# A selective scan over 256 chunks: one unit of A*dt and exp moves from step 2 to step 8, and the loop body grows from four chunks to fourteen

### What does this kernel compute?

```python
def step(h, inp):
    u_t, dt_t, B_t, C_t = inp
    dA = jnp.exp(dt_t[:, :, None] * A)
    h = dA * h + (dt_t * u_t)[:, :, None] * B_t[:, None, :]
    y_t = jnp.einsum('bds,bs->bd', h, C_t)
    return (h, y_t)
...
x_norm = _layernorm(x, ln1_w, ln1_b)
x1 = x_norm.reshape(bs, n1 * n2, d)
x2 = x_norm.transpose(0, 2, 1, 3).reshape(bs, n1 * n2, d)
xm = _mamba(jnp.concatenate([x1, x2], axis=0), ...)
y = _layernorm(xm, ln2_w, ln2_b)
return x + y1 + y2
```

### What was edited?

`UNROLL` goes from 4 to 14, so the loop over 28 chunks makes two passes instead of seven. A new function names the units of a step: step 2 has none, steps 3 to 7 the unit that the step before had until now, step 8 has two, and all other steps are as they were. TensorE's `arg` and ScalarE's `exps` both go by it.

```diff
-UNROLL = 4
+UNROLL = 14
+
+
+def units_of(k):
+
+    if 2 <= k < 8:
+        return (k + AHEAD - 1,) if k > 2 else ()
+    return (k + AHEAD - 1, k + AHEAD) if k == 8 else (k + AHEAD,)
...
             def step(c, r, k, first, last, bare):
                 outer(c, r, k)
                 add_carry(c, k)
-                arg(c, k + AHEAD)
+                for m in units_of(k):
+                    arg(c, m)
                 if k >= 5:
                     add_states(c, k)
...
                 if k != 4 or bare:
-                    exps(c, k + AHEAD)
+                    for m in units_of(k):
+                        exps(c, m)
...
                     if not drained:
                         set_w(c + 1, 1 - r, 0)
-                        exps(c + 1, 4 + AHEAD)
+                        for m in units_of(4):
+                            exps(c + 1, m)
```

### What did one profiled run look like?

How to read it: one execution, slowest core, us unless ns; L and a number is a source line. 1 busy time by engine, 2 the same in 40 slices (tenths; PEclk the granted TensorE clock), 3 DMA queues, 4 the chain that set the end, 5 groups by cost and what they waited for, 6 DMA issues and landing times.

```text
span 21343.3 us, 1354841 instructions
## 1 busy us (share of the span) xinstructions
PE 17893.5 (84%) x594632; PEld 15671.8 (73%) x594632; DVE 20112.3 (94%) x9234; ACT 14797.4 (69%) x26423; POOL 12167.8 (57%) x21038
## 2 busy tenths in 40 slices
PE   7888888888888888888888888888888888888888
PEld 6777777777777777777777777777777777777777
DVE  7999999999999999999999999999999999999999
ACT  6766776676666767666766667676676666666666
POOL 4555555555555555555555555555555555555555
PEclk8999999999999999999999999999999999999999
DMA  2232323223232322223232222322222232323222
GB/s 78 79 85 80 84 81 84 81 80 85 79 84 80 84 81 83 81 80 84 80 84 80 80 84 80 85 79 83 81 82 83 79 85 80 85 79 84 81 80 83
DMA packets 3602752, 1744.81 MB, mean 82 GB/s; under 512 B 1855057, under 2 KB 3530321, under 8 KB 3596386
## 3 DMA queue, kind: packets, MB, share of 16 engines
q1 hardware_dynamic: 3596386, 1653.43, 27.7%
HBM read 944.59 MB, written 707.79 MB: 77 GB/s over the span
## 4 chain that ended last, share of the span: by engine, by line
PE 26%; SPq 25%; DVE 16%; issue 16%; ACT 6%; DMA 6%; POOL 6%; DVEq 0%; ACTq 0%; POOLq 0%
DVE h L838 16%; SPq L360 8%; PE y_ps L506 8%; PE in_ps L465 7%; SPq L404 5%; PE arg_ps L492 4%; SPq L399 3%; DMA up_d<-u_part 3%; SPq L366 3%; SPq L387 2%; DMA u_diag<-up_d 2%; SPq L381 2%; PE in_ps L478 2%; ACT decay L649 2%; PE fr_ps L536 1%
## 5 line engine op out<-in xcount | busy, mean ns | idle before, releaser
L838 DVE TENSOR_TENSOR_SCAN h<-decay,in_ps 128x1024 f32<-128x1024 f32 x8192 | 19886.3, 2517 | 1111.4 <-PE in_ps L478 1032.0
L649 ACT ACTIVATE decay<-arg_ps 128x1008 f32<-128x1008 f32 x8198 | 9723.6, 1186 | 6360.9 <-PE arg_ps L492 6272.7
L465 PE MATMUL in_ps<-u_diag,b_lhs 128*128 128x64 bf16 x131072 | 5474.4, 197 | 2746.1 <-DVE h L838 2157.9
L465 PEld LDWEIGHTS in_ps<-u_diag,b_lhs 128*128 128x128 bf16 x131072 | 4683.6, 100 | 3773.0 <-DVE h L838 2667.6
L506 PE MATMUL y_ps<-h,w_y 128*32 128x64 f32 x262144 | 5688.4, 236 | 99.0 <-issue 88.9
L506 PEld LDWEIGHTS y_ps<-h,w_y 128*32 128x32 f32 x262144 | 4550.5, 117 | 483.7 <-issue 135.8
L492 PE MATMUL arg_ps<-dt_rhs,a_diag 32*128 32x64 bf16 x131168 | 3478.4, 193 | 451.7 <-ACT first_a L650 342.1
L492 PEld LDWEIGHTS arg_ps<-dt_rhs,a_diag 32*128 32x128 bf16 x131168 | 2471.6, 95 | 773.2 <-ACT first_a L650 488.7
L478 PE MATMUL in_ps<-first_b,ident_b 128*128 128x8 bf16 x49152 | 2468.6, 170 | 0.3 <-issue 0.2
L891 POOL TENSOR_TENSOR first<-first_a,carry 128x64 f32<-128x64 f32 x2016 | 760.3, 377 | 2797.8 <-ACT first_a L650 2460.5
L909 POOL COPY carry<-h 128x64 f32<-128x64 f32 x2048 | 521.8, 255 | 2837.4 <-DVE h L838 2836.3
(11 more groups left out here) (99 smaller groups left out, 16770.2 us busy)
## 6 DMA issues: line engine op xcount, KB each, us to landing
up_d<-u_part SPq DMA_DIRECT2D x2056, 256.0 KB, 3.3
u_diag<-up_d SPq DMA_DIRECT2D x8200, 64.0 KB
dt_rhs<-dt_d SPq DMA_DIRECT2D x4112, 64.0 KB
dt_d<-dt_part SPq DMA_DIRECT2D x1542, 64.0 KB, 2.3
b_lhs<-bp_d SPq DMA_DIRECT2D x514, 128.0 KB, 8.1
xt<-in_x SPq DMA_DIRECT2D x516, 64.0 KB
bp_d<-b_part SPq DMA_DIRECT2D x2056, 16.0 KB, 1.9
res<-in_x SPq DMA_DIRECT2D x256, 64.0 KB, 2.2
```

The costliest lines, as they stand in the source:

```text
L465: nc.tensor.matmul(in_ps[:, k % 2, b, :, n * TB:(n + 1) * TB].rearrange("p j (t z) -> p t j z", z=2), b_lhs[:, r, (k // VU) * TB + n, :], ...
L649: nc.scalar.activation(decay[:, k % NDEC, :, :, 1:TS], arg_ps[:, :, :, 1:TS], ACT.Exp)
L838: nc.vector.tensor_tensor_scan(h[:, g % 2, :, :, u].rearrange("p a t -> p (a t)"), decay[:, k % NDEC, :, :, :].rearrange("p b j t -> p (b ...
```

### What were the times without the change?

| | |
|---|---|
| median of 3 runs | 21369.04 us |
| profiled execution: time, span | 21345.2 us, 21343.3 us |
| VectorE busy | 20112.3 us (94%) |
| scan (L838) | 8192 instructions, 19886.3 us busy |
| idle before scans | 1111.4 us, of it 1032.0 us ended by TensorE's add_carry (L478) |
| TensorE busy | 17893.5 us (84%) |
| ScalarE busy | 14797.4 us (69%) |
| GpSimd busy | 12167.8 us (57%) |
| mean granted clock of TensorE | 0.935 |
| wait before the first scan of a pass of the loop, three in a row (start of the scan) | 2.92 us (9218.98), 3.02 us (9550.69), 2.50 us (9882.23) |

### Faster or slower?

Run time stayed within half a per cent, down by 0.39%.

With the change the kernel takes 21288.28 us (median of 5 runs, 21265.51 to 21298.96) against 21369.04 us: the ratio is 0.9961 with a 95% interval of 0.995 to 0.9973. It is faster by some 80 us, less than half of the 184 us forecast, and inside the range given.

A forecast was written before the change was run, and what follows sets the result against it. VectorE's scan was taken to bound the kernel, busy 94% of the span. Fewer jumps (about 112 us) plus the moved unit (net 0.3 us x 256, about 75 us) gave 187 us off 21,369: 21,185 us, range 21,080 to 21,310.

The forecast's parts named there:

- the sum: Whole kernel: about 112 us from jumps plus about 75 us from the moved unit, 187 us off 21,369.
- The jump of the loop body costs 2.8 us, 40 fewer give 112 us: Chunk starts behind a loop jump: each costs about 2.8 us more; five fewer in eight sequences save about 112 us.
- Leaving A*dt out of step 2 gives back some 0.5 us a chunk: Step 2: TensorE waits 1.15 us for ScalarE's exp, delaying scans of steps 3 and 4; removal returns some 0.5 us.
- TensorE's wait in step 2: Step 2: 1.15 us for ScalarE's previous exp, said to make scans late by 0.40 us at step 3, similarly step 4.
- The pair in step 8 costs 0.2 us: Step 8: second A*dt waits 1.25 us for the first exp (one arg_ps); estimated 0.2 us reaches the scans.
- the strongest way to a slower time: Step 8's pair delays ScalarE and TensorE; scans 9 to 11 lose 1.2 us every chunk; chance of slower 0.05.
- The slower end named, 21,420 us: Kernel time if scans 9 to 11 lose 1.2 us in every chunk, more than both gains: near 21,420 us.
- its wait of 342.1 us for the exp: TensorE's waits for ScalarE's exp, as in step 2: 342 us in all, in 609 cases.
- Time is lost only where a scan waits: Whole kernel: VectorE's scan is busy 94% of the span; only scans waiting for TensorE's input lose time.

### Why was the prediction wrong?

The measured time lies in the range, and faster was right; the sum was more than twice too large (187 us, measured 81). The main cause: the saving comes from the loop body, and the move of the unit adds nothing on top of it. With the fourteen-chunk body alone the kernel took 0.9966 of the time before (0.9955 to 0.9978), with the whole change 0.9961 (0.995 to 0.9973). What leaving step 2 out gives back, the pair in step 8 takes.

- **The jump of the loop body costs 2.8 us, 40 fewer give 112 us.** Right in kind, too large. The starts with a jump that the prediction shows wait 2.4 to 3.0 us before scan 0 and were set against one start inside the body that waits 0.19 us; the starts without a jump wait 0.81 us on average. In the trace before, a chunk that ends in a jump and the one behind it together take 2.6 us more than others (48 times, some 127 us); after the change the 8 jumps left cost 6.1 us each (49 us). That is 78 us, and the longer body alone measured 0.34% or 73 us. The unseen term was that a jump left in the changed kernel costs more than twice as much as one before: VectorE waits 5.37 us behind it where it waited 2.74, since TensorE stops twice and not once. The body's length alone does not do this: with 26 idle matmuls added to each chunk of the same fourteen-chunk body TensorE stopped once and VectorE waited 3.15 us.
- **Leaving A*dt out of step 2 gives back some 0.5 us a chunk.** Right, and a little small: from step 0 to the statistics behind step 4 a chunk takes 13.03 us with the whole change and 13.90 us with the longer body alone. The waits at steps 3 to 5 fell from 0.38 us to 0.02. That TensorE's wait in step 2 was what made scan 4 late is not shown: in the chunk that the prediction shows, scan 4 waited 0.45 us for GpSimd's copy of the carried state (start 10224.90), though with the move this wait went too.
- **The pair in step 8 costs 0.2 us.** This is the term that failed; that no more than 0.2 us of the wait reaches the scans was put without a row. The waits before scans 9 to 11 grew by 1.2 us a chunk, just what the prediction had named as the strongest way to a slower time, with a chance of 5% for slower as a whole. I had priced the wait in TensorE's order, which it would have hidden in the slack of step 8, and not what follows from it: behind idle times of 1.26 and 0.47 us the granted clock fell (a mean of 0.66 over 5 us), the same matmuls took 1.6 times as long as at full clock, and scan 10 was late. Chunks of the changed kernel in which the clock did not fall there (85 of 256) wait 0.05 us before scans 9 to 11, the others 1.80. With the same wait filled by 26 idle matmuls the clock stayed at 1.00 and the waits before scans 9 to 11 fell to 0.14 us; with the first A*dt of the pair done ahead of the other work of step 8 they fell to 0.13 us.
- **The slower end named, 21,420 us, did not come**, though its 1.2 us did. Set against the longer body alone, the move shortens the chunk's start by 0.87 us and lengthens the rest by 0.88 us, and not by 1.2, since a second path takes up the difference: u for the next chunk goes over GpSimd, SyncE's queue and the DMA to step 0, and is about as long as the scans. While the scans lose time, it catches up, and scan 0 waits 0.57 us where it waits 0.92 with the longer body alone. The same path hid the repair: with the pair's loss removed alone the time was 0.9937, only 0.24% better than the change. With u's store ahead of another load in SyncE's queue, which brought u some 2.3 us sooner, the same removal was worth 274 us (0.9876 to 0.9748). Here the prediction's model, in which a gain before one scan is a gain in time, was at fault: each wait was counted by itself. The trace before had shown the second path. In the chain that ended last SyncE's queue held more than VectorE, and TensorE's wait for u was longer in total than its wait of 342.1 us for the exp, which the prediction went after:

```profile
PE 26%; SPq 25%; DVE 16%; issue 16%; ACT 6%; DMA 6%; POOL 6%; DVEq 0%; ACTq 0%; POOLq 0%
```
```profile
PE in_ps L465 <- DMA u_diag<-up_d: 436.2, 177, 5.1
```

- **Time is lost only where a scan waits.** Not so. Against the longer body alone the whole change adds 126 us of idle time before scans (1053.8 to 1179.9 us), and the scans themselves take 161 us less (19892.0 to 19731.1 us). Why they are shorter was not tested.

Open: the moved unit alone, with the body of four chunks, cost 0.43%, while on top of the longer body it cost nothing. Read in the other order, the longer body on top of the moved unit is worth 0.8% (1.0043 to 0.9961), so how the saving is shared out depends on which part comes first. In the traces a jump with the chunk behind it costs 3.5 us with the moved unit alone instead of 2.6, and the other chunks take 82.5 us instead of 82.25; why the two changes work on each other in this way was not tested.

### What carries over to other kernels?

Before two producers of a single buffer are put back to back, count the consumer's time as idle time of the engine, and ask what its clock does behind it: here 1.26 us of waiting were harmless as such and cost 1.2 us a step later. A wait that is removed brings its time only if no other path of the same length ends at the same place; reorder the in-order DMA queue as well, since here it held most of a gain of 274 us back. A loop jump has a price that is read at the first instruction of a pass, and it has to be read again when the body changes: VectorE waited 2.74, 5.37 and 3.15 us behind it in three kernels here, the last two with bodies of the same fourteen chunks.

### What did the runs show of the hardware?

- The jump of the changed kernel stops TensorE twice, for 4.18 and 2.61 us around two matmuls, with nothing to wait for that the profile shows. The Trainium skill, "Runtime: NRT & Kernel Launch", section "Instruction fetch mechanics", says that a taken branch out of the instructions held on the engine has to fetch its target before it goes on; the trace agrees with a stop of that kind. The DMA's instruction queue q8 moved 16,384 bytes from 12014.05 to 12015.55, in the first stop, and as many from 12017.60 to 12018.66, in the second; TensorE went on 1.8 and 1.6 us after these. With the added idle matmuls q8 moved such a block in the one stop too (11991.94 to 11993.75, TensorE going on at 11995.54) and the next one from 11995.84, while TensorE worked. (The trace puts the end of that one stop down to the landing of u; stops of the same length at other jumps it puts down to nothing.) So it looks as if the second stop came where only two matmuls of the loop's start lay in the first block; moving the loop's start alone was not tested.
- TensorE's clock fell behind short waits: in the 5 us from 10055.00 it was busy for 3.26 us, with waits of 1.26 and 0.47 us, and then came a stretch at a mean of 0.66. Matmuls that nobody reads, 0.93 us of them a chunk, kept it at 1.00, and the kernel with them was 46 us shorter, of which I estimate some 22 us for its cheaper jumps.
- Scans are not of constant length. Their sum was 19886 and 19892 us in the two kernels with the unit in step 2, 19724 to 19731 us in the three with the pair's wait, and 19780 to 19792 us in the three where it was shortened or filled. The first two scans behind a wait take 2.23 us each (rows of 4.47 us), those of a long run about 2.45. So a wait costs a little less than its length: from step 5 to step 21 the changed kernel waits 1.4 us a chunk more than the kernel before and takes 1.15 us longer. Which engine's work slows the scans was not tested.
- The same load of b_lhs kept SyncE's queue for 4.89 us ahead of the store of u and for 3.18 us behind it (4.8 and 3.0 us on average).
